# Adapter bias formed in PSUM for two batches, a warm-up that starts on other data, and a reordered first expert tile

## The chip, the cores and the metric

The kernel runs on one core of a Trainium2 chip. The metric is the device time of one execution in microseconds (us). Three runs of the kernel before took 608.75, 609.00 and 609.69 us, so the median is 609.00. The engines are named as in the profile: PE is TensorE (PEld its weight load), DVE is VectorE, ACT is ScalarE, POOL is GpSimd; SPq, ACTq and POOLq are the queues that issue DMAs.

## The reference

There are 16 batches of 256 tokens with 256 features, 8 adapter profiles, one shared expert and 8 routed experts of inner size 1024, of which each token uses the best two.

```
Wd, bd, Wu, bu, g, b = the adapter of this batch, picked by itok[batch]
z = relu(x @ Wd + bd)
y = x + z @ Wu + bu
n = (y - mean(y)) * rsqrt(var(y) + 1e-5) * g + b
probs = softmax(n @ gate_w + gate_b); the best 2 of 8, renormalised
out = x + n + mlp_shared(n) + sum over the 2 experts of weight * mlp_expert(n)
mlp(n) = gelu(n @ w1 + b1) @ w2 + b2
```

## The kernel before

One program holds five instruction streams, one for each engine, written out by hand and joined by semaphores. Nothing is scheduled by a tool: each engine runs its stream in the order in which the code emits it, and a wait holds up all that is behind it on that engine.

The work has three stages.

**Prologue.** Batches 0 and 1 go ahead of everything. For a batch `b` SyncE loads `x` turned (`xT`, two halves of 128 features by 256 tokens), the packed adapter weights (`wpk`: 256 columns of Wd, 256 of Wu, one of the lower bias), the upper bias copied to all partitions (`ups`) and gain and shift (`gbs`). `down(b)` multiplies on TensorE, `relu(b)` adds the lower bias and clips on ScalarE, `up(b)` multiplies by Wu into a PSUM bank, `u_of(b)`. On GpSimd, `xb(b)` adds `ups` to `x` in SBUF. On VectorE, `statistics(b)` adds that sum to the PSUM result and takes mean and variance; `first_gain(b)` and `first_shift(b)` finish the norm, with a square root on GpSimd (`root`) between them. `turn(b)` turns the result back by matmuls against the identity, and `high_turned`, `low_turned` split it into two f16 halves. Matmuls run on such pairs of halves. Beside this VectorE takes maxima of the small inputs (L906 to L912, `spread_maxima`, `row_scale`) that give the scale of the split, and the first shared weight unit is loaded, scaled and split (`unit_sums`, `unit_high`, `first_low`). `warm(n)` issues n matmuls whose result nothing reads; the first 14 wait for a memset of VectorE (`v_zpad`).

**Shared expert.** 32 steps, four for each pair of batches: `gemm1`, `gelu`, `high_h`, `low_h`, `gemm2`, with the norms of later batches between them. The rows of pair 2 and later reach TensorE by a DMA transpose (`turn_rows`); `gemm1(2, 0)` waits for it.

**Routed experts.** 39 tiles. For a tile, `select(n)` on VectorE works out the token weights from rows that a DMA brought (`xgm`); `split_h(n, c)` splits the gelu results of chunk c (of four); `weigh_bias` on GpSimd and `first_bias` on ScalarE use the weights of `select`; `expert_gemm2(n)` on TensorE waits for the last of the tile's splits (`ve_lo`) and runs behind `expert_gemm1(n + 1)`.

The stream of VectorE around the first tile is set by these lines:

```
for n in range(NX + 1):
    if n < NX:
        select(n)
        ...
        for c in range(4):
            split_h(n, c)
            ...
            if n == 0 and c == 0:
                shared_rows(B - 3)
```

and the start of TensorE's by these:

```
pe.wait_ge(v_zpad, 1)
warm(14)
...
down(0)
...
up(0)
down(1)
up(1)
warm(4)
turn(0)
```

## Time and profile before

| what | us |
|---|---|
| the three runs, median | 609.00 |
| the profiled execution | 608.44 |
| its span, first to last instruction | 606.7 |
| PE busy in the span | 593.5 (98%) |
| DVE busy | 491.7 (81%) |
| POOL busy | 400.2 (66%) |
| ACT busy | 388.0 (64%) |

The page names TensorE for 88% of the chain that ended last, VectorE for 5%, ScalarE for 3%. Those shares are means over the whole span. In the page's 40 slices of 15 us TensorE is at 7, 8, 9 and 9 tenths in the first four and at 8 again in the fifth, and from then on at 9 or more up to the last.

### The profile page before, as it was taken

The page shows a single profiled execution, that of the slowest core. Times are in us where ns is not written, and L with a number is a line of the kernel's source. Part 1 is how long each engine was busy: PE and PEld are TensorE (multiplying, and loading weights), DVE is VectorE, ACT ScalarE, POOL GpSimd, SP SyncE. Part 2 cuts the span into 40 slices and gives each one's busy share as a digit, 9 for nine tenths or more (in the row PEclk, how much of TensorE's full clock was granted, in tenths as well). Part 3 has the DMA queues.
Part 4 walks back from the last instruction along what each step waited for, and adds up shares of the span by engine and source line. Part 5 has one row for each costly group of instructions (what it writes and reads, how often), then busy time and mean ns, then how long its engine had stood idle before and what let it go on. Part 6 is the DMA issues. An engine that isn't in the chain of part 4 may idle for free.

```text
span 606.7 us, 16950 instructions
## 1 busy us (share of the span) xinstructions
PE 593.5 (98%) x5111; PEld 483.0 (80%) x5111; DVE 491.7 (81%) x1220; ACT 388.0 (64%) x666; POOL 400.2 (66%) x326
## 2 busy tenths in 40 slices
PE   7899899999999999999999999999999999999998
PEld 3556577677666678888888888888888899889987
DVE  4999868787878978798989898998987777887861
ACT  2696967776868876667776757676855544455530
POOL 4354868987756623959595957686867766666662
PEclk9999999999999999999999999999999999999999
DMA  8998979994666948789596747667344543343313
GB/s 278 341 210 240 197 153 301 217 279 113 150 132 203 289 113 221 127 151 151 111 143 133 152 121 132 135 131 141 56 70 92 91 67 61 65 69 57 40 24 88
DMA packets 120454, 88.67 MB, mean 146 GB/s; under 512 B 71474, under 2 KB 107570, under 8 KB 120114
## 3 DMA queue, kind: packets, MB, share of 16 engines
q1 hardware_dynamic: 102482, 64.83, 43.7%
q0 software_dynamic: 15600, 21.12, 20.4%
q10 hardware_dynamic: 2288, 1.64, 0.9%
q8 instruction: 48, 0.79, 0.5%
q14 instruction: 36, 0.29, 0.2%
HBM read 44.78 MB, written 25.99 MB: 117 GB/s over the span
## 4 chain that ended last, share of the span: by engine, by line
PE 88%; DVE 5%; ACT 3%; issue 2%; SPq 1%; DMA 1%; POOL 0%; ACTq 0%
PE Y L1640 31%; PE H L1602 30%; PE Y L1516 10%; PE H L1501 10%; PE U L1435 1%; PE Z L1424 1%; PE H L1526 1%; ACT hf L764 1%; PE H L1618 1%; SPq L383 1%; DVE wreg L977 1%; DMA xT<-wreg 1%; DVE wreg L974 1%; ACT wreg L698 1%; ACT wreg L755 0%
## 5 line engine op out<-in xcount | busy, mean ns | idle before, releaser
L834 ACT ACTIVATE hf<-H,prme 128x256 f32<-128x256 f32 (+1 forms) x312 | 150.3, 543 | 118.0 <-issue 98.1
L1602 PE MATMUL H<-xT,wreg 128*128 128x256 f16 (+1 forms) x1872 | 194.0, 263 | 0.4 <-issue 0.3
L1640 PE MATMUL Y<-wreg,hh 128*128 x1136 | 188.4, 273 | 0.6 <-DVE hl L1341 0.4
L664 POOL DMA_INDIRECT out_y<-xT,xgm x71 | 117.8, 1659 | 101.3 <-DVE xT L1368 73.0
L1602 PEld LDWEIGHTS H<-xT,wreg 128*128 x1872 | 169.2, 98 | 19.2 <-issue 1.6
L1640 PE MATMUL Y<-wreg,hl 128*128 x568 | 154.8, 273 | 0.0
L653 POOL TENSOR_SCALAR b2w<-b2t,wsel 128x256 f32<-128x256 f32 x71 | 109.6, 1842 | 22.5 <-DMA b2t<-in_b 12.5
L1640 PEld LDWEIGHTS Y<-wreg,hh 128*128 128x128 f16 x1136 | 110.9, 98 | 15.4 <-issue 1.5
L1341 DVE SCALAR_TENSOR_TENSOR hl<-hf,prme,hh 128x512 f16<-128x512 f32 (+1 forms) x156 | 114.6, 734 | 5.5
L1339 DVE TENSOR_SCALAR hh<-hf,prme 128x512 f16<-128x512 f32 (+1 forms) x156 | 93.4, 599 | 27.1 <-ACT hf L834 24.3
L1501 PE MATMUL H<-xT,wreg 128*128 128x512 f16 x384 | 89.1, 379 | 3.0 <-DMA xT<-wreg 1.9
L611 POOL DMA_INDIRECT xs_rows<-wreg x64 | 71.4, 1116 | 27.8 <-issue 17.1
L1516 PE MATMUL Y<-wreg,hh 128*128 128x256 f16 x448 | 74.9, 273 | 0.4 <-DVE hl L1246 0.4
L1501 PEld LDWEIGHTS H<-xT,wreg 128*128 128x128 f16 x384 | 36.4, 98 | 44.7 <-DMA xT<-wreg 2.3
L1516 PE MATMUL Y<-wreg,hl 128*128 128x256 f16 x224 | 61.1, 273 | 0.0
L1640 PEld LDWEIGHTS Y<-wreg,hl 128*128 128x128 f16 x568 | 55.6, 98 | 6.2
L764 ACT ACTIVATE hf<-H,prm 128x512 f32<-128x512 f32 x64 | 47.5, 771 | 14.8 <-PE H L1501 13.7
L1246 DVE SCALAR_TENSOR_TENSOR hl<-hf,prm,hh 128x1024 f16<-128x1024 f32 x32 | 41.3, 1291 | 16.5 <-ACT hh L772 16.2
L657 POOL TENSOR_TENSOR b2w<-b2w,xT 128x512 f32<-128x512 f32 (+1 forms) x39 | 51.9, 1331 | 3.3
L1516 PEld LDWEIGHTS Y<-wreg,hh 128*128 128x128 f16 x448 | 43.6, 98 | 11.6 <-DVE hl L1246 1.1
L1368 DVE SCALAR_TENSOR_TENSOR xT<-Y,wsel,b2w 128x256 f32<-128x256 f32 x71 | 31.3, 477 | 22.7 <-PE Y L1640 21.7
L755 ACT ACTIVATE wreg<-stage,sm 128x2048 f16<-128x2048 f32 x18 | 36.0, 1999 | 16.1 <-DVE prmr L967 12.4
(221 smaller groups left out, 652.6 us busy)
## 6 DMA issues: line engine op xcount, KB each, us to landing
stage<-in_w SPq DMA_DIRECT2D x17, 1024.0 KB, 6.0
b2t<-in_b SPq DMA_DIRECT2D x39, 128.0 KB, 3.0
wreg<-in_wpack SPq DMA_DIRECT2D x16, 256.5 KB, 4.8
wreg<-in_xt SPq DMA_DIRECT2D x16, 256.0 KB, 5.5
wreg<-in_vecs SPq DMA_DIRECT2D x16, 256.0 KB, 4.7
wreg<-wreg POOLq DMA_DIRECT2D x16, 256.0 KB, 6.4
out_y<-wreg SPq DMA_DIRECT2D x16, 256.0 KB, 5.7
wreg<-in_x SPq DMA_DIRECT2D x14, 256.0 KB, 6.8
```

Of the source, the lines that this page charges most:

```text
L611: pool.indirect_dma_start(xs_d, bass.IndirectOffsetOnAxis(pos[:, p % 3, i, q:q + 1], 0), xr[:, p % 3, i, 0:RH].bitcast(I32), None).then_in ...
L653: pool.tensor_scalar(b2w[:, n % 2, j, :], b2t[:, n % 3, :], wsel[:, n % 4, 0, j:j + 1], None, ALU.mult).then_inc(q_b2, 1)
L657: pool.tensor_tensor(w, w, b2f[:, 0:blocks(n), :], ALU.add).then_inc(q_b2, 1)
L664: pool.indirect_dma_start(out_rows, bass.IndirectOffsetOnAxis(xgm[:, n % 6, j, 3:4].bitcast(I32), 0), yo_of(n)[:, j, :], None, bounds_chec ...
L764: act.activation(hf[:, g % 4, :], H[g % 3][:, :], ACT.Gelu_apprx_tanh, bias=pr[:, c:c + 1], scale=pr[:, 8:9]).then_inc(a_g, 1)
L834: act.activation(hf[:, c, half * w:(half + 1) * w], H[c][:, half * w:(half + 1) * w], ACT.Gelu_apprx_tanh, bias=pr[:, ch:ch + 1], scale=pr ...
L1339: dve.tensor_scalar(he_of(n, hh)[:, dst], hf[:, c, 0:w], pr[:, 9:10], None, ALU.mult).then_inc(v_own, 1)
L1341: dve.scalar_tensor_tensor(he_of(n, hl)[:, dst], hf[:, c, 0:w], pr[:, 9:10], he_of(n, hh)[:, dst], ALU.mult, ALU.subtract).then_inc(ve_lo, 1)
L1501: m = pe.matmul(H[g % 3][:, :], wsh[:, 0, h, k * 1024 + c * P:k * 1024 + c * P + P], xp[:, a + k, :, :], start=n == 0, stop=n == 5)
L1516: m = pe.matmul(Y[b % 2][:, j % 2 * D:(j % 2 + 1) * D], hx[:, t % 2, c * 512 + j * P:c * 512 + (j + 1) * P], wsh[:, 1, h, c * D:(c + 1) * ...
L1602: m = pe.matmul(H[c][:, half * w:(half + 1) * w], we[:, bass.ds(e + h * 2048 + k * 1024 + col, P)], xp[:, a + k, 0:w], start=i == 0, stop= ...
L1640: m = pe.matmul(result(n, j), he_of(n, hx)[:, c * w + j * P:c * w + (j + 1) * P], we[:, bass.ds(e + 4096 + h * 2048 + c * D, D)], start=c ...
```

## The change

Three things are done.

1. For batches 0 and 1, `x` plus upper bias no longer comes from GpSimd. The packed weights get two more columns with the upper bias laid along the partitions (513 columns become 515), and ScalarE's new `bias_turned(b)` adds it to the turned `x` in two instructions. TensorE's new `add_x(b)` puts the sum into the PSUM bank of `up(b)` by four matmuls against the identity, and `up(b)` adds to it. `statistics(b)` and `first_gain(b)` then read PSUM, and the add on VectorE is gone for these two batches; so are `xb(0)` and `xb(1)` on GpSimd and the loads of `ups` for them. The plain `x` of these batches, now needed only by `residual`, is loaded later and on SyncE's queue, and the three small loads on ScalarE's queue stand first, gate weights ahead.
2. The first 14 `warm` matmuls take a tile of ones that GpSimd's first memset writes, where they took VectorE's zeros. Of the later ones, four ahead of `turn(0)` go, and six ahead of `turn(1)` become four.
3. On the first expert tile `select(0)` moves behind the splits of chunks 0 and 1, and `shared_rows(B - 3)` behind those of chunk 2.

```
@@ -354,12 +354,15 @@
             def load_xT(b):
                 if b >= 3:
                     sp.wait_ge(p_z, b - 2)
+                if b in (3, 4):
+                    sp.wait_ge(a_xs, 2 * (b - 2))
                 ...
             def load_adapter(b):
                 if b >= 3:
                     sp.wait_ge(p_up, b - 2)
-                    sp.wait_ge(q_xb, b - 2)
+                if b >= 5:
+                    sp.wait_ge(q_xb, b - 4)
@@ -454,7 +457,6 @@
             def load_first(b):
                 ...
-                sp.dma_start(ups[:, b, :], vecs[bass.ds(r, 1), 0:D].broadcast_to([P, D])).then_inc(d_up[b], 16)
@@ -474,6 +476,8 @@
             load_gb(3)
+            load_x(0)
+            load_x(1)
             load_x(4)
@@ -544,8 +548,8 @@
         def gpsimd_program(pool):
+            pool.memset(ones[:, :], 1.0).then_inc(q_set, 1)
             pool.memset(ident[:, :], 0.0).then_inc(q_set, 1)
-            pool.memset(ones[:, :], 1.0).then_inc(q_set, 1)
@@ -590,6 +594,8 @@
             def residual(b):
                 normed(pool, b)
+                if b < 2:
+                    pool.wait_ge(d_x[b], 16)
@@ -610,8 +616,6 @@
-            xb(0)
-            xb(1)
             root(0, 0, 2)
@@ -676,13 +680,18 @@
-            act.dma_start(acc_of(0), x[0].rearrange("(j p) d -> p j d", p=P)).then_inc(d_x[0], 16)
-            for dst, src in ((gnb_t[:, :], gnb.rearrange("t e (a c) -> (t e a) c", c=32)),
-                             (b1t[:, :, :], b1),
-                             (gw[:, :, :], gate_w.rearrange("(k p) e -> p k e", p=P))):
+            for dst, src in ((gw[:, :, :], gate_w.rearrange("(k p) e -> p k e", p=P)),
+                             (gnb_t[:, :], gnb.rearrange("t e (a c) -> (t e a) c", c=32)),
+                             (b1t[:, :, :], b1)):
                 ...
-            act.dma_start(acc_of(1), x[1].rearrange("(j p) d -> p j d", p=P)).then_inc(d_x[1], 16)
+            def bias_turned(b):
+                act.wait_ge(d_xT[b], 16)
+                act.wait_ge(d_wp[b], 16)
+                for k in range(2):
+                    act.activation(yb_of(b)[:, k * 256:(k + 1) * 256], xT[:, b, k * 256:(k + 1) * 256], ACT.Identity,
+                                   bias=wpk[:, b, 513 + k:514 + k]).then_inc(a_xs, 1)
@@ -771,7 +780,9 @@
+            bias_turned(0)
             relu(0)
+            bias_turned(1)
             relu(1)
             unit_sums(0)
             load_second()
@@ -969,10 +980,13 @@
             def statistics(b):
                 dve.wait_ge(p_up, b + 1)
-                dve.wait_ge(q_xb, b + 1)
                 y = yb_of(b)
-                dve.tensor_tensor(y, u_of(b)[:, :], y, ALU.add).then_inc(v_y, 1)
-                dve.wait_ge(v_y, b + 1)
+                if b < 2:
+                    y = u_of(b)
+                else:
+                    dve.wait_ge(q_xb, b - 1)
+                    dve.tensor_tensor(y, u_of(b)[:, :], y, ALU.add).then_inc(v_y, 1)
+                    dve.wait_ge(v_y, b + 1)
@@ -1007,13 +1021,14 @@
             def first_gain(b):
                 ...
-                    dve.scalar_tensor_tensor(y[:, j * D:(j + 1) * D], y[:, j * D:(j + 1) * D], mv[:, 0, i, 0:1], gbs[:, b, 0, :],
-                                             ALU.subtract, ALU.mult).then_inc(v_own, 1)
-                    next(own)
+                    t = dve.scalar_tensor_tensor(y[:, j * D:(j + 1) * D], u_of(b)[:, j * D:(j + 1) * D], mv[:, 0, i, 0:1], gbs[:, b, 0, :],
+                                                 ALU.subtract, ALU.mult)
+                t.then_inc(v_y, 1)
@@ -1380,7 +1395,8 @@
                 if n < NX:
-                    select(n)
+                    if n:
+                        select(n)
@@ -1393,7 +1409,9 @@
-                        if n == 0 and c == 0:
+                        if n == 0 and c == 1:
+                            select(0)
+                        if n == 0 and c == 2:
                             shared_rows(B - 3)
@@ -1425,6 +1443,14 @@
+            def add_x(b):
+                pe.wait_ge(a_xs, 2 * b + 2)
+                pe.wait_ge(q_ident, 1)
+                for j in range(2):
+                    for k in range(2):
+                        pe.matmul(u_of(b)[:, j * D + k * P:j * D + (k + 1) * P], yb_of(b)[:, k * 256 + j * P:k * 256 + (j + 1) * P], ident[:, :],
+                                  start=j == 0 and k == 0, stop=False, skip_group_check=True)
+
             def up(b):
                 ...
-                    t = pe.matmul(u_of(b)[:, j * D:(j + 1) * D], zT[:, b % 2, j * P:(j + 1) * P], wpk[:, b % 3, 256:512], start=True, stop=True)
+                    t = pe.matmul(u_of(b)[:, j * D:(j + 1) * D], zT[:, b % 2, j * P:(j + 1) * P], wpk[:, b % 3, 256:512],
+                                  start=b >= 2, stop=True, skip_group_check=b < 2)
@@ -1523,12 +1550,12 @@
             def warm(n):
                 for i in range(n):
-                    pe.matmul(H[0][:, :], zpad[:, 0, 0:P], zpad[:, 0, 0:512], start=True, stop=True)
+                    pe.matmul(H[0][:, :].rearrange("p (a b) -> p a b", a=4), ones[:, :], bc(ones[:, :].unsqueeze(1), [P, 4, P]), start=True, stop=True)
             ...
-            pe.wait_ge(v_zpad, 1)
+            pe.wait_ge(q_set, 1)
             warm(14)
@@ -1537,15 +1564,16 @@
+            add_x(0)
             up(0)
             down(1)
+            add_x(1)
             up(1)
-            warm(4)
             turn(0)
             unit_bound(0)
             down(2)
             up(2)
-            warm(6)
+            warm(4)
             turn(1)
```

On TensorE, the kernel before has this from its first matmul to `turn(0)` (L1424 is `down`, L1435 `up`, L1446 `turn`, L1526 `warm`, L1535 and L1539 the two matmuls that spread the maxima):

```order
L1526 MATMUL H<-wreg 128x512 x14
L1535 MATMUL H<-ident,wreg 12x128
L1424 MATMUL Z<-wreg 128x256 x2
L1539 MATMUL H<-wreg 128x12
L1435 MATMUL U<-wreg 128x256 x2
L1424 MATMUL H<-wreg 128x256 x2
L1435 MATMUL H<-wreg 128x256 x2
L1526 MATMUL H<-wreg 128x512 x4
L1446 MATMUL Y<-ident,wreg 128x128 x4
```

The changed kernel has there (L1442 `down`, L1451 `add_x`, L1461 `up`, L1473 `turn`, L1553 `warm`):

```order
L1553 MATMUL H<-wreg 128x512 x14
L1562 MATMUL H<-ident,wreg 12x128
L1442 MATMUL Z<-wreg 128x256 x2
L1566 MATMUL H<-wreg 128x12
L1451 MATMUL U<-ident,wreg 128x128 x4
L1461 MATMUL U<-wreg 128x256 x2
L1442 MATMUL H<-wreg 128x256 x2
L1451 MATMUL H<-ident,wreg 128x128 x4
L1461 MATMUL H<-wreg 128x256 x2
L1473 MATMUL Y<-ident,wreg 128x128 x4
```

Four matmuls of 128 columns stand ahead of each of the two `up`, and the four warm matmuls ahead of `turn(0)` are gone.

On VectorE, the first batch's norm stands like this before (L974 is the add of `statistics`, L977 and L981 the statistics, L1010 `first_gain`, L992 to L996 the root's refinement, L1019 `first_shift`):

```order
L872 RECIPROCAL sm<-sm 128x1
L974 TENSOR_TENSOR wreg<-U,wreg 128x512
L977 BN_STATS wreg<-wreg 128x6 x2
L981 BN_AGGR wreg<-wreg 128x2 x2
L987 TENSOR_SCALAR wreg<-wreg 128x2
L1010 SCALAR_TENSOR_TENSOR wreg<-wreg 128x256 x2
L992 SCALAR_TENSOR_TENSOR wreg<-wreg 128x2
L994 TENSOR_TENSOR wreg<-wreg 128x2
L996 SCALAR_TENSOR_TENSOR wreg<-wreg 128x2
L1019 SCALAR_TENSOR_TENSOR wreg<-wreg 128x256 x2
L974 TENSOR_TENSOR wreg<-H,wreg 128x512
```

And in the changed kernel (L991 and L995 the statistics, L1024 `first_gain`, L1034 `first_shift`):

```order
L883 RECIPROCAL sm<-sm 128x1
L991 BN_STATS wreg<-U 128x6 x2
L995 BN_AGGR wreg<-wreg 128x2 x2
L1001 TENSOR_SCALAR wreg<-wreg 128x2
L1024 SCALAR_TENSOR_TENSOR wreg<-U,wreg 128x256 x2
L1006 SCALAR_TENSOR_TENSOR wreg<-wreg 128x2
L1008 TENSOR_TENSOR wreg<-wreg 128x2
L1010 SCALAR_TENSOR_TENSOR wreg<-wreg 128x2
L1034 SCALAR_TENSOR_TENSOR wreg<-wreg 128x256 x2
L991 BN_STATS wreg<-H 128x6 x2
```

The add is gone, and statistics and gain read the PSUM banks U and H.

On VectorE at the first expert tile, before (L1352 to L1358 are `select`, L1339 and L1341 `split_h`, L1254 `shared_rows`):

```order
L1352 TENSOR_SCALAR wsel<-xgm,prme 128x2
L1354 SCALAR_TENSOR_TENSOR wsel<-xgm,prme 128x2
L1356 TENSOR_TENSOR wsel<-wsel,xgm 128x2
L1358 TENSOR_SCALAR wsel<-wsel,prme 128x2
L1339 TENSOR_SCALAR hh<-hf,prme 128x512
L1341 SCALAR_TENSOR_TENSOR hl<-hf,prme,hh 128x512
L1254 SCALAR_TENSOR_TENSOR wreg<-Y,prm,wreg 128x512
L1339 TENSOR_SCALAR hh<-hf,prme 128x512
L1341 SCALAR_TENSOR_TENSOR hl<-hf,prme,hh 128x512
L1339 TENSOR_SCALAR hh<-hf,prme 128x512
L1341 SCALAR_TENSOR_TENSOR hl<-hf,prme,hh 128x512
```

And in the changed kernel (L1367 to L1373 are `select`, L1354 and L1356 `split_h`, L1269 `shared_rows`):

```order
L1354 TENSOR_SCALAR hh<-hf,prme 128x512
L1356 SCALAR_TENSOR_TENSOR hl<-hf,prme,hh 128x512
L1354 TENSOR_SCALAR hh<-hf,prme 128x512
L1356 SCALAR_TENSOR_TENSOR hl<-hf,prme,hh 128x512
L1367 TENSOR_SCALAR wsel<-xgm,prme 128x2
L1369 SCALAR_TENSOR_TENSOR wsel<-xgm,prme 128x2
L1371 TENSOR_TENSOR wsel<-wsel,xgm 128x2
L1373 TENSOR_SCALAR wsel<-wsel,prme 128x2
L1354 TENSOR_SCALAR hh<-hf,prme 128x512
L1356 SCALAR_TENSOR_TENSOR hl<-hf,prme,hh 128x512
L1269 SCALAR_TENSOR_TENSOR wreg<-Y,prm,wreg 128x512
```

The four instructions of `select(0)` went behind two splits, and `shared_rows` behind three.

## Rows read from the trace of the kernel before

**Rows 1.** Windows: busy us per engine (instructions), granted clock, DMA share, GB/s.

```profile
8.00:16.00 8.00, 5.54 (x23) 3.57 (x24) 6.85 (x23) 2.95 (x4) 3.42 (x3) 1.00 1.04 365
...
80.00:216.00 136.00, 136.00 (x1000) 93.19 (x999) 108.84 (x365) 102.55 (x128) 99.87 (x93) 1.00 0.77 200
```

**Rows 2.** Timeline: start us, us, engine, line, operation, count [idle before, releaser].

```profile
73.00 2.76 PE L1501 MATMUL H<-xT,wreg 128*128 128x512 f16 x12 [1.92 <-DMA xT<-wreg]
```

**Rows 3.** Timeline of the first 16 us.

```profile
0.81 0.20 POOL L547 MEMSET ident<- 128x128 f32 x1 [0.29 <-POOLq L1692]
...
1.66 6.01 PE L1526 MATMUL H<-wreg 128*128 128x512 f16 x14 [1.66 <-DVE wreg L896]
...
3.01 0.35 SPq L456 DMA_DIRECT2D wreg<-in_wpack  x1
...
6.70 0.23 DVE L906 TENSOR_REDUCE wreg<-b1t 128x9 f32<-128x72 f32 x1 [4.94 <-DMA wreg<-in_gate_w]
...
7.94 1.13 PE L1424 MATMUL Z<-wreg 128*128 128x256 f32 x4
...
8.34 1.26 POOL L579 TENSOR_TENSOR wreg<-wreg 128x512 f32<-128x512 f32 x1 [4.00 <-DMA wreg<-in_vecs]
8.34 1.28 DVE L921 TENSOR_SCALAR wreg<-ident,sm 12x12 f32<-12x12 f32 x1
...
9.11 0.47 ACT L691 ACTIVATE wreg<-Z,wreg 128x256 f32<-128x256 f32 x1 [4.02 <-PE Z L1424]
...
9.68 0.39 PE L1539 MATMUL H<-wreg 12*128 12x12 f32 x2 [0.61 <-DVE wreg L921]
...
9.99 1.13 PE L1435 MATMUL U<-wreg 128*128 128x256 f32 x4
...
10.64 0.21 DVE L931 TENSOR_SCALAR sm<-mxa 128x1 f32<-128x1 f32 x1
...
11.34 0.69 DVE L974 TENSOR_TENSOR wreg<-U,wreg 128x512 f32<-128x512 f32 x1
...
12.07 0.75 DVE L977 BATCH_NORM_STATS2 wreg<-wreg 128x6 f32<-128x256 f32 x2
...
13.80 1.91 ACT L743 ACTIVATE wreg<-stage 128x2048 f16<-128x2048 f32 x1 [1.30 <-DMA stage<-in_w]
```

**Rows 4.** Timeline from 16 to 42 us.

```profile
15.70 0.68 DVE L974 TENSOR_TENSOR wreg<-H,wreg 128x512 f32<-128x512 f32 x1
...
15.83 1.16 PE L1446 MATMUL Y<-ident,wreg 128*128 128x128 f32 x8 [1.29 <-DVE wreg L1019]
...
19.30 2.00 ACT L755 ACTIVATE wreg<-stage,sm 128x2048 f16<-128x2048 f32 x1 [0.82 <-DVE sm L872]
...
19.50 1.46 PE L1526 MATMUL H<-wreg 128*128 128x512 f16 x6
...
20.80 1.05 PE L1446 MATMUL Y<-ident,wreg 128*128 128x128 f32 x8
...
21.89 0.69 ACT L703 ACTIVATE xT<-Y,sm 128x512 f16<-128x512 f32 x1 [0.58 <-PE Y L1446]
...
23.41 1.47 PE L1501 MATMUL H<-xT,wreg 128*128 128x512 f16 x6 [0.70 <-DVE xT L1026]
...
25.78 1.91 ACT L743 ACTIVATE wreg<-stage 128x2048 f16<-128x2048 f32 x1 [2.55 <-DMA stage<-in_w]
...
32.79 2.07 ACT L698 ACTIVATE wreg<-wreg 128x256 f32<-128x256 f32 x4 [0.71 <-DVE wreg L1002]
```

**Rows 5.** Timeline at the first expert tile, 216 to 236 us.

```profile
220.72 0.23 DVE L1352 TENSOR_SCALAR wsel<-xgm,prme 128x2 f32<-128x2 f32 x1 [1.31 <-DMA xgm<-xs_rows]
...
225.63 1.58 POOL L657 TENSOR_TENSOR b2w<-b2w,xT 128x512 f32<-128x512 f32 x1
...
226.00 1.49 DVE L1339 TENSOR_SCALAR hh<-hf,prme 128x512 f16<-128x512 f32 x1
...
228.42 0.41 PE L1640 MATMUL Y<-wreg,hh 128*128 x2 [0.45 <-DVE hl L1341]
```

12 lines of the change are left out of this document (7 added, 5 removed).

## The prediction

> **What bounds the kernel now.** I read the busy windows first, then the waits of TensorE, then the timeline wherever TensorE stands still. In the windows TensorE is busy for all of the 136 us from 80 to 216, but for only 5.54 of the 8 us from 8 to 16, while VectorE has 6.85 [rows 1]. So a gain must come from a place where TensorE waits. There are three. One is the prologue up to the first `gemm1`, at 23.41 [rows 4]. One is `gemm1(2, 0)` at 73.00, which stood 1.92 us for the DMA transpose of pair 2 [rows 2]. That transpose ends the chain of waits, which runs from the prologue over VectorE and ScalarE. What the prologue loses or gains is therefore handed on to 73 us as long as this chain moves as a whole, and from there on TensorE is the bound and keeps it. The third place is the first expert tile, where `gemm2(0)` stood 0.45 us for the last split [rows 5].
>
> In the prologue the chain goes: 14 warm matmuls from 1.66, ended by 7.67; `down(0)` at 7.94; VectorE's L921 from 8.34 to 9.62, which should be tiny (12x12) and took 1.28 because GpSimd's `xb(0)` ran over the very same stretch; the spreading matmul L1539 behind it at 9.68; `up(0)` at 9.99; then VectorE's add at 11.34 and the statistics at 12.07 [rows 3].
>
> **The start of TensorE.** The warm matmuls will wait for GpSimd's first memset, which stood at 0.81 for 0.20 [rows 3]: start about 1.05, not 1.66, and with the same 6.01 us the end is 7.06. The maxima must be there by then. Before, they waited for the gate weights until 6.70 [rows 3]; the three small loads now stand one or two places further up their queue with no load of `x` among them, so I cost them at nothing. If they came no earlier, the matmul behind the warm ones would start about 0.2 later than I say.
>
> **down(0) and L921.** A small matmul of the kind of L1539 (0.39) follows, so `down(0)` starts at 7.45 and ends at 8.58 (1.13), if its weights are there. They were issued at 3.01 and landed at 7.94, 4.9 us later [rows 3]. Of what shared the DMA engines then, `x(1)` (262 KB) and the broadcast `ups(0)` (131 KB) are gone. The bounds are no change (7.94) and soon enough (7.45); I take the second. L921 starts 0.67 behind the warm matmuls, at 7.73, and with `xb(0)` gone takes what the like L931 takes, 0.21, not 1.28. So it is no longer waited for, and L1539 follows `down(0)`: 8.58 to 8.97.
>
> **What is added.** `bias_turned` is four ScalarE instructions of 128x256; four such (L698) took 2.07, so 1.04 for a batch [rows 4]. The first two lie in the 4.02 us that ScalarE waited ahead of `relu(0)` at 9.11 [rows 3], if the weights are there by about 7.5; without that cover `add_x(0)` would be late by up to 1.04. `add_x` is four matmuls against the identity, like `turn`, which took 1.05 and 1.16 [rows 4]. It stands on the path: 8.97 to 10.02, then `up(0)` 1.13 to 11.15. The old path had `up(0)` done at 11.12, but VectorE then needed the add (0.69) and reached the statistics at 12.07. Now they start at about 11.15, which is 0.9 sooner. `row_scale` (from 10.07 to 11.34 before) ends by 10.24 and does not hold them. That statistics and gain read PSUM no row shows; the add with a PSUM operand takes 0.69 for 512 columns and the statistics from SBUF 0.75 for two times 256 [rows 3], so I bound it by a tenth to either side and take nothing.
>
> **The second batch.** From the first statistics to the second add were 3.63 us (12.07 to 15.70) [rows 3, 4]. That puts the second batch at 14.78, and its add (0.68, to 16.38) is gone as well: 1.6 sooner. `up(1)` must be ready: 11.15 plus `down` 1.13, `add_x` 1.05, `up` 1.13 is 14.46, so it is, with 0.3 to spare. VectorE then frees `unit_high(0)`, 19.30 before, at 17.7. It ends at 19.7, and `first_low(0)` follows.
>
> **To the first gemm1.** Now TensorE's side is the late one. `turn(0)` follows the first norm, 0.92 sooner than 15.83, so the warm matmuls ahead of `turn(1)`, at 19.50 before, start at 18.58; four at 1.46 / 6 = 0.24 instead of six save 0.49. `turn(1)` starts at 20.80 - 0.92 - 0.49 = 19.39, and `high_turned(1)` (21.89 before), the last `low_turned` and `gemm1` move by the same 1.41 [rows 4]: `gemm1` at 22.0 instead of 23.41.
>
> **Is it kept up to 73 us?** ScalarE is the engine that could fail to follow. Its `unit_sums(1)` waited for a load until 25.78, and only 0.71 us are idle between there and `norm(1)` at 32.79 [rows 4]. That load is issued behind `unit_sums(0)`, which waited for its own data until 13.80 [rows 3]. Now SyncE's queue has 262 KB less in front (`ups` of two batches) and issues sooner, and ScalarE is free when `relu(1)` is done, about 12.8: 1.0 sooner. With the 0.71 to spare ScalarE can follow by 1.7, more than the 1.41. The DMA engines are full, 365 GB/s and a share of 1.04 from 8 to 16 us [rows 1]; `x(0)` and `x(1)` go behind the loads up to `gbs(3)` and ahead of `x(4)`, `x(5)` and the weights of batch 4. Those 524 KB are 1.4 us at that rate, but they are bytes that left the first microseconds, so what lands in the twenties lands about when it did. `residual(0)`, which now waits for `x(0)`, has as its cover `first_low(0)`, done about 21.0, and two adds of 1.26 [rows 3] that stand ahead of it on GpSimd; were `x(0)` later than 23.5, `root(1)` behind it would be late. I keep the whole 1.4.
>
> **The first expert tile.** `select(0)` started at 220.72 after waiting 1.31 for a DMA, with all four splits behind it; the last split's first half stood from 226.00 for 1.49 us, beside GpSimd's L657 until 227.21 [rows 5]. With two splits in the wait, the last one should be done about two microseconds sooner and `gemm2(0)` not wait. The ends are 0.45 saved, and 0.4 lost if ScalarE, which needs `select` for its bias before its last gelu, is late by the four small instructions (0.84 at 0.23 or less each) less the 0.45. GpSimd may also block the later split again. I take 0.4 saved.
>
> **The sum.** The profiled execution took 608.44 (span 606.7). 608.44 - 1.41 - 0.4 = 606.6. It stands 0.56 below the median of the runs, 609.0; on that scale the forecast is 607.2.
>
> **The rule on the clock.** The granted clock is written as 1.00 throughout [rows 1], yet the 14 first matmuls took 6.01 / 14 = 0.43 us each [rows 3] and the six later ones 0.24 for the same shape [rows 4]: 1.2 GHz, then 2.4 GHz, with `down(0)` at 7.94 at the fast level. The Trainium skill (TensorE: Matmul & The Clock Gate, "What's actually happening") says that the slow clock is the default and only activity releases it, and that the moment differs from run to run. The rows agree on slow first, fast later; one trace cannot show the other half. By that rule starting sooner need not end the slow stretch sooner, and idle time where the four warm matmuls were could bring it back; both are rivals below, priced from rows.
>
> **Rivals.**
> - *The weights of batch 0 land no earlier* (7.94). For it: 4.9 us from issue, while the engines were loaded. Against: two of the loads beside it are gone. It takes 7.94 - 7.45 = 0.5 from the gain: 607.7.
> - *ScalarE's second weight load still lands at 25.78.* For it: full DMA engines. Against: it is issued about 1.0 sooner. The gain up to 73 us shrinks to the 0.71: 609.0 - 0.7 - 0.4 = 607.9.
> - *The clock rises after the warm matmuls have ended.* `down(0)` and L1539 then run at 0.43 / 0.24 = 1.77 of their time: (1.13 + 0.39) x 0.77 = 1.2 lost, 608.4. For it: all 14 ran slow. Against: 6 us of matmuls are issued as before.
> - *Slower: the clock falls in the gap ahead of `turn(0)`*, where the four warm matmuls stood. `turn`, `down`, `up`, four warm ones and `turn(1)` (1.16 + 1.13 + 1.13 + 0.97 + 1.05 = 5.4) then take 4.2 more; `gemm1` starts at 26.2, 2.8 later than before: 609.0 + 2.8 - 0.4 = 611.4. It decides once the loss passes 1.8 us. Against: before, TensorE stood 1.29 us ahead of `turn(0)` [rows 4] and stayed fast; now the gap is 14.46 to 14.78.
> - *The prologue's gain is lost before 73 us*, the transposes landing when they did: 608.6. Against: they hang on the chain, not on a clock time.
> - *More gain*: the clock rises while the warm matmuls run and the last four take 0.24: about 0.75 more, 606.4.
>
> **How the numbers follow.** Forecast 0.50; weights 0.15; ScalarE's load 0.10; clock late 0.08; more gain 0.07; lost before 73 us 0.05; clock falls 0.05. The likeliest is 607.2. Runs within 0.2% of 609.0 (607.8 to 610.2) count as no change, about what a measurement of this kernel can tell. Faster: nearly all of the forecast (0.47), more gain (0.07), over half of the weights (0.09), a part of the load (0.03): 0.66. Slower: the falling clock and a little for the unforeseen: 0.07. Same: 0.27. The range goes from the further gain to the case lost before 73 us: 605.9 to 608.6.
>
> **What would show it.** Right: warm matmuls from about 1.05; L921's successor near 0.2 us; the first statistics near 11.15 and the second near 14.8; `gemm1` near 22.0; its third pair near 71.6 with the wait of about 1.9 still there; no wait of `gemm2(0)` at the first tile. Wrong: `down(0)` waiting for its weights, `add_x(0)` waiting for ScalarE, matmuls of 0.43 us per 512 columns behind `turn(0)`, or a wait of TensorE ahead of 73 us that has grown by what the prologue saved.

## The result, and the profile after

The changed kernel took 605.69 us (median of 8 runs) beside 608.73 (8 runs) of the kernel before: ratio 0.995, 95% interval 0.9933 to 0.9966, so 3.0 us faster. My forecast was 1.8 us faster and a time of 607.2, with a range whose fast end was 605.9: the direction was right, the size was not. The profiled execution took 604.14 us, span 602.4.

The timeline of the first 16 us of the kernel after (start us, us, engine, line, operation [idle before, releaser]), to be laid beside [rows 3]:

```profile
1.06 5.23 PE L1553 MATMUL H<-wreg 128*128 128x512 f16 x14 [1.06 <-POOL wreg L551]
...
3.02 0.36 SPq L459 DMA_DIRECT2D wreg<-in_wpack  x1
...
6.08 1.28 ACT L693 ACT_TABLE_LOAD   x1 [6.08 <-DMA wreg<-in_wpack]
...
6.54 1.13 PE L1442 MATMUL Z<-wreg 128*128 128x256 f32 x4
...
6.96 0.22 DVE L932 TENSOR_SCALAR wreg<-ident,sm 12x12 f32<-12x12 f32 x1
7.38 0.91 ACT L693 ACTIVATE wreg<-wreg 128x256 f32<-128x256 f32 x2
...
8.34 1.16 PE L1451 MATMUL U<-ident,wreg 128*128 128x128 f32 x8 [0.34 <-ACT wreg L693]
...
10.40 0.77 DVE L991 BATCH_NORM_STATS2 wreg<-U 128x6 f32<-128x256 f32 x2 [1.04 <-PE U L1461]
...
11.40 0.39 ACTq L681 DMA_DIRECT2D stage<-in_w  x1
...
13.88 0.76 DVE L991 BATCH_NORM_STATS2 wreg<-H 128x6 f32<-128x256 f32 x2
14.02 1.16 PE L1473 MATMUL Y<-ident,wreg 128*128 128x128 f32 x8 [1.04 <-DVE wreg L1034]
```

The warm matmuls end at 6.29 and not at the 7.06 that I worked out, the weights of batch 0 are there by 6.08 and the statistics start at 10.40, where I said 11.15. New is what ScalarE does: the load of its activation table stands behind the wait for those weights, 1.28 us, and makes `add_x(0)` wait 0.34. In the kernel before it ran at 3.81, ahead of the wait of `relu(0)`, and held nothing. The next rows, from 16 to 34 us, answer to [rows 4]:

```profile
18.46 0.36 SPq L367 DMA_DIRECT2D wreg<-in_wpack  x1
...
21.18 1.47 PE L1528 MATMUL H<-xT,wreg 128*128 128x512 f16 x6 [0.70 <-DVE xT L1041]
...
23.06 1.91 ACT L752 ACTIVATE wreg<-stage 128x2048 f16<-128x2048 f32 x1 [2.07 <-DMA stage<-in_w]
...
27.17 1.13 PE L1442 MATMUL Z<-wreg 128*128 128x256 f32 x4 [2.37 <-DMA wreg<-in_wpack]
...
29.27 2.06 ACT L707 ACTIVATE wreg<-wreg 128x256 f32<-128x256 f32 x4
```

The first `gemm1` comes 2.2 sooner than in [rows 4], ScalarE's `unit_sums(1)` (`L752`) 2.7 sooner, and its `norm(1)` (`L707`, before L698), which finishes the norm of batches 2 and 3, 3.5 sooner. And there is a wait that no step of mine held: `down(4)` stands 2.37 us for the weights of batch 4, issued at 18.46. Before, it ran at 27.16 without a wait. Then `gemm1(2, 0)`, for [rows 2], and the first expert tile, for [rows 5] (TensorE, VectorE, TensorE):

```profile
69.34 2.76 PE L1528 MATMUL H<-xT,wreg 128*128 128x512 f16 x12 [0.77 <-DMA xT<-wreg]
```

```profile
218.80 0.22 DVE L1367 TENSOR_SCALAR wsel<-xgm,prme 128x2 f32<-128x2 f32 x1
...
222.16 1.63 DVE L1356 SCALAR_TENSOR_TENSOR hl<-hf,prme,hh 128x512 f16<-128x512 f32 x1
```

```profile
224.25 0.41 PE L1668 MATMUL Y<-wreg,hh 128*128 x2
```

`gemm1(2, 0)` starts 3.7 sooner and waits 0.77 where it waited 1.92; `select(0)` no longer waits for its rows; `gemm2(0)` has no wait. The last split was still slowed to 1.63 beside GpSimd, but now there was room for it.

### The profile page after: what moved, and what is told of

Read it like the earlier page. It is cut to its first block, busy times and chain, and to the rows that moved or that the text cites. A ratio compares the mean times of both kernels' runs of the same rounds, so it can differ in the third digit from the quotient of the medians.

```text
span 602.4 us, 16968 instructions
## 1 busy us (share of the span) xinstructions
PE 591.5 (98%) x5121; PEld 484.5 (80%) x5121; DVE 492.3 (82%) x1218; ACT 389.5 (65%) x670; POOL 399.8 (66%) x324
## 4 chain that ended last, share of the span: by engine, by line
PE 88%; DMA 4%; DVE 3%; ACT 3%; issue 1%; SPq 1%; POOL 0%; ACTq 0%; DVEq 0%
PE Y L1668 31%; PE H L1630 31%; PE H L1528 10%; PE Y L1543 9%; DMA wreg<-in_wpack 2%; PE U L1461 2%; PE Z L1442 2%; DMA stage<-in_w 1%; PE H L1646 1%; ACT hf L773 1%; SPq L386 1%; ACT hh L781 1%; PE Y L1473 1%; DMA xT<-wreg 1%; PE U L1646 0%
## 5 line engine op out<-in xcount | busy, mean ns | idle before, releaser
L668 POOL DMA_INDIRECT out_y<-xT,xgm x71 | 121.9, 1717 | 98.3 <-DVE xT L1383 52.3
L657 POOL TENSOR_SCALAR b2w<-b2t,wsel 128x256 f32<-128x256 f32 x71 | 104.8, 1734 | 22.8 <-DMA b2t<-in_b 13.1
L1356 DVE SCALAR_TENSOR_TENSOR hl<-hf,prme,hh 128x512 f16<-128x512 f32 (+1 forms) x156 | 115.3, 739 | 5.5
L1354 DVE TENSOR_SCALAR hh<-hf,prme 128x512 f16<-128x512 f32 (+1 forms) x156 | 89.6, 574 | 25.0 <-ACT hf L845 23.3
L661 POOL TENSOR_TENSOR b2w<-b2w,xT 128x512 f32<-128x512 f32 (+1 forms) x39 | 54.8, 1404 | 3.2
L1261 DVE SCALAR_TENSOR_TENSOR hl<-hf,prm,hh 128x1024 f16<-128x1024 f32 x32 | 44.5, 1390 | 14.2 <-ACT hh L781 14.0
L773 ACT ACTIVATE hf<-H,prm 128x512 f32<-128x512 f32 x64 | 47.3, 771 | 13.6 <-PE H L1528 13.3
```

Source lines behind the costliest of these rows:

```text
L657: pool.tensor_scalar(b2w[:, n % 2, j, :], b2t[:, n % 3, :], wsel[:, n % 4, 0, j:j + 1], None, ALU.mult).then_inc(q_b2, 1)
L661: pool.tensor_tensor(w, w, b2f[:, 0:blocks(n), :], ALU.add).then_inc(q_b2, 1)
L668: pool.indirect_dma_start(out_rows, bass.IndirectOffsetOnAxis(xgm[:, n % 6, j, 3:4].bitcast(I32), 0), yo_of(n)[:, j, :], None, bounds_chec ...
L773: act.activation(hf[:, g % 4, :], H[g % 3][:, :], ACT.Gelu_apprx_tanh, bias=pr[:, c:c + 1], scale=pr[:, 8:9]).then_inc(a_g, 1)
L1354: dve.tensor_scalar(he_of(n, hh)[:, dst], hf[:, c, 0:w], pr[:, 9:10], None, ALU.mult).then_inc(v_own, 1)
L1356: dve.scalar_tensor_tensor(he_of(n, hl)[:, dst], hf[:, c, 0:w], pr[:, 9:10], he_of(n, hh)[:, dst], ALU.mult, ALU.subtract).then_inc(ve_lo, 1)
```

## The experiments

Eighteen experiments, four of them one of the two kernels unchanged, ran in five sets, each set on one chip with its own runs of the kernel before. The medians of before in the sets were 608.71 (e1 to e4), 607.66 (e5, e6, e9, e11), 608.28 (e7, e8, e10, e12), 607.69 (e13 to e16) and 607.60 (e17, e18). The ratio is to the kernel before of the same set. All other columns are from one profile each, starts in us with the wait of TensorE in brackets; "behind xgm" is the start of the first `gemm2(0)` less the issue of the load of its rows by SyncE, with the wait for the last split in brackets.

| kernel | median | ratio, 95% | first gemm1 | unit_sums(1) | norm(1) | down(4) [wait] | gemm1(2,0) [wait] | behind xgm [wait] |
|---|---|---|---|---|---|---|---|---|
| before | 608.73 | | 23.41 | 25.78 | 32.79 | 27.16 | 73.00 [1.92] | 9.93 [0.45] |
| e3 before | 607.99 | 0.9975-1.0005 | 23.13 | 25.08 | 32.51 | 26.72 | 72.66 [1.85] | 10.24 [0.96] |
| e6 warm only | 608.37 | 0.9988-1.0022 | 23.06 | 25.62 | 32.44 | 26.99 [0.30] | 72.49 [1.75] | 10.00 [0.98] |
| e18 early w2 | 608.00 | 0.9991-1.0019 | 23.00 | 25.12 | 31.32 | 27.78 [1.16] | 71.68 [1.77] | 9.70 [0.61] |
| e11 tile only | 608.23 | 0.9984-1.0012 | 22.48 | 25.63 | 31.84 | 27.20 [1.10] | 72.65 [2.51] | 9.31 |
| e13 tile only | 606.56 | 0.9963-0.9995 | 23.18 | 25.11 | 32.56 | 26.64 | 73.14 [2.27] | 9.22 |
| e1 old tile | 609.03 | 0.9985-1.0020 | 21.18 | 23.40 | 29.61 | 27.36 [2.55] | 69.62 [0.85] | 11.13 [2.02] |
| e5 PSUM only | 607.66 | 0.9967-1.0001 | 22.29 | 23.55 | 30.18 | 27.78 [1.86] | 69.98 [0.78] | 11.37 [2.23] |
| after | 605.69 | 0.9933-0.9966 | 21.18 | 23.06 | 29.27 | 27.17 [2.37] | 69.34 [0.77] | 9.25 |
| e4 after | 606.97 | 0.9960-0.9990 | 21.17 | 23.22 | 29.43 | 27.39 [2.60] | 70.08 [1.03] | 9.22 |
| e12 after | 606.15 | 0.9953-0.9984 | 21.31 | 23.75 | 29.95 | 27.52 [2.58] | 70.25 [0.68] | 8.98 |
| e16 after | 605.56 | 0.9948-0.9982 | 21.34 | 23.00 | 29.36 | 27.03 [2.07] | 69.21 [0.78] | 9.25 |
| e2 old warm | 605.46 | 0.9932-0.9967 | 21.54 | 23.14 | 29.57 | 27.16 [1.99] | 69.57 [1.00] | 9.27 |
| e9 table | 605.51 | 0.9939-0.9973 | 21.63 | 23.23 | 29.65 | 27.26 [2.01] | 71.54 [1.19] | 9.19 |
| e8 weights | 605.80 | 0.9946-0.9976 | 21.06 | 23.50 | 29.70 | 25.44 [0.75] | 70.39 [1.06] | 9.03 |
| e10 both | 605.46 | 0.9933-0.9967 | 20.51 | 23.66 | 29.87 | 25.82 [1.69] | 70.83 [1.35] | 9.01 |
| e7 x first | 605.00 | 0.9940-0.9970 | 22.52 | 24.43 | 30.64 | 25.98 | 69.84 [0.69] | 9.12 |
| e14 x, table | 605.26 | 0.9945-0.9983 | 21.62 | 24.15 | 30.62 | 25.82 [0.58] | 70.20 [1.26] | 9.30 |
| e15 warm 20 | 605.51 | 0.9948-0.9983 | 22.78 | 23.89 | 30.82 | 27.33 [0.93] | 70.32 [0.89] | 9.26 |
| e17 late w2 | 606.01 | 0.9960-0.9988 | 21.54 | 24.24 | 30.45 | 27.09 [1.93] | 70.91 [0.73] | 9.23 |

### How big is the gain: e4, e12, e16, and e3

The changed kernel and the kernel before, unchanged.

> The changed kernel once more, unchanged. Theory A: the warm matmuls again take another time than 5.23 (up to 6.0, and gemm1(0, 0) then starts later by up to 0.8 than 21.18), the transposes something from 7.4 to 8.6. Theory B: 5.23 and 7.45 again, within 0.1. By both its median is 2 to 4 us below the kernel before.

> The changed kernel once more, unchanged, as the measure of the three runs beside it. Theory A (its time from execution to execution hangs on where TensorE stands for two microseconds or more, at down(4) and at gemm1(2,0), and on whether the granted clock falls behind that): median 605 to 607, down(4) waiting 1.9 to 2.6 for the weights of batch 4, which land at 27.1 to 27.5 whatever the warm matmuls did, and the first gemm1 at 21.18 or later by as much as the warm matmuls end behind 6.6. Theory B (the first median, 605.69, was a lucky draw and the gain is the 1.8 that I predicted): median 606.8 to 607.5, and the same profile.

> The changed kernel, unchanged, as the measure of the three beside it. Theory A: median 605.7 to 607.0, that is 1.5 to 3.0 below the kernel before in the same set; down(4) waits 1.9 to 2.6 and its weights land at 27.1 to 27.5; gemm2(0) of the first tile starts 9.0 to 9.3 us behind the issue of the first tile's rows, with no wait for a split. Theory B (the first result was only chance): less than 1.5 below the kernel before.

> The kernel before once more, unchanged, to see what differs from one execution to the next. In its first profile the 14 warm matmuls took 6.01 us (all at 1.2 GHz) and the four DMA transposes of pair 2 took 8.60 us from the first issue (64.40) to gemm1(2, 0) (73.00); the changed kernel had 5.23 and 7.45. Theory A (these two differ by chance from execution to execution): the second profile has other values, for the warm matmuls anywhere from 3.4 to 6.0 and for the transposes possibly near 7.5. Theory B (the change made both shorter): again 6.0 and about 8.6. By both the time against itself is 0 within about 1 us.

The gain in the four sets was 3.0, 1.7, 2.1 and 2.1 us; e3 lay 0.7 beside the other runs of the same kernel in its set, which is what such a median can be off. The 44 executions of the changed kernel reach from 603.83 to 609.15. So the size of the gain is near 2, and the first set was its largest draw.

Part of that scatter can be named. For each run the mean granted clock is on record, and it is 1.000 or 0.999, or else 0.997 or 0.994. The five profiles in which the clock falls in the middle of the work (e1, e5, e9, e11, e17; last section) are just the five profiled runs at 0.997. So this number tells of each run whether the clock fell. It did in 24 of the 44 runs of the changed kernel, with a median of 606.8 there and 605.2 in the other 20, and in 42 of the 154 runs of the kernel before in the five sets, with 609.7 there and 607.6 in the others. Between runs without a fall the gain is 2.3; the changed kernel falls twice as often and loses a part of it.

### The parts alone: e1, e5, e11, e13

In e1 the first tile's order is undone in the changed kernel; e11 and e13 do it alone in the kernel before. The same lines change both ways:

```
-                    if n:
-                        select(n)
+                    select(n)
...
-                        if n == 0 and c == 1:
-                            select(0)
-                        if n == 0 and c == 2:
+                        if n == 0 and c == 0:
                             shared_rows(B - 3)
```

> The changed kernel with the first expert tile in the old order. If the order was worth what the profiles show, gemm2(0) of the first tile waits again for the last split, 0.45 us, and the median is 0.4 to 0.5 above the changed kernel's. If the wait was only moved (the weights of select late on ScalarE and GpSimd), there is no wait elsewhere to be seen and the median is the same within 0.2.

> Only the third part is done on the kernel before: select(0) behind the splits of chunks 0 and 1, shared_rows(B-3) behind those of chunk 2; the prologue is the old one. Theory A (the old order hangs on when the rows of the first tile land, and costs about 1 to 2 us in most executions, of which the profile before happened to show a cheap one with 0.45): gemm2(0) waits for nothing, and the median lies 1.0 to 2.0 below the kernel before. Theory B (the 0.4 us that I predicted is what it is worth): the median lies 0.2 to 0.5 below. In both the first gemm1 stays at 23.1 to 23.4.

> The kernel before with the new order of the first tile alone, a second time; its first profile had a wait of 2.51 at gemm1(2,0) with the granted clock at 0.66 behind it. Theory A (the order of the tile is worth its wait of 0.45 to 1.0 there, and more only where TensorE comes to the tile sooner, as in the changed kernel): gemm2(0) 9.0 to 9.4 behind the issue of the first tile's rows and no wait; median 0.2 to 1.0 below the kernel before. Theory B (on the old prologue the order is worth nothing, as its first median said): median within 0.2 of the kernel before, with a wait elsewhere that takes the place of the one removed.

In e5 the tile, the start of the warm matmuls (as in e2 below, with the memsets) and their counts are all undone, so that the PSUM part with its loads is left:

```
-            pe.wait_ge(q_set, 1)
+            pe.wait_ge(v_zpad, 1)
             warm(14)
...
+            warm(4)
             turn(0)
...
-            warm(4)
+            warm(6)
             turn(1)
```

> Only the first part is done (bias, x and adapter in PSUM, with its loads): the old tile order, the old start of the warm matmuls and the old warm(4) and warm(6) between the adapters' matmuls. Theory A (the PSUM part alone carries nearly all of the 2.2 us of the prologue): the first gemm1 at 21.9 to 22.2, that is 1.2 or more sooner than 23.41, the later transposes' wait near 1.0, and the first tile's gemm2 waiting 0.4 to 2.0 us; median 1.0 to 2.0 below the kernel before. Theory B (the three parts add up as I predicted, so that the early warm start and the fewer warm matmuls are 0.6 and 0.5 of the 1.4): the first gemm1 at 22.5 to 23.1 and the median less than 0.8 below.

In the medians the new prologue without the new tile gained nothing: 609.03 beside 608.71 (e1) and 607.66 beside 607.66 (e5). The new tile without the new prologue gained nothing in e11 and 1.1 in e13. Both together gained 1.7 to 3.0. The terms do not add up, and the profiles show a reason. The waits from 200 to 232 us of e1 (us in total, times, longest), followed by the windows of e1 and of e5 (busy per engine, then granted clock, DMA share, GB/s):

```profile
DVE wsel L1367 <- DMA xgm<-xs_rows: 2.9, 1, 2.9
...
PE Y L1665 <- DVE hl L1356: 2.0, 1, 2.0
```

```profile
228.00:232.00 4.00, 4.00 (x26) 3.01 (x25) 3.86 (x8) 3.52 (x8) 0.00 (x0) 0.65 1.20 311
```

```profile
228.00:232.00 4.00, 3.45 (x17) 2.49 (x18) 3.82 (x10) 3.44 (x6) 0.00 (x0) 0.59 1.06 341
```

With the new prologue and the old tile, VectorE stands 2.9 (e5: 3.5) for the rows of the first tile with the splits behind it, TensorE stands 2.0 (e5: 2.23) for the last split, and then the granted clock falls to 0.65 and 0.59. In the old kernel these were 1.31 and 0.45 [rows 5], 1.79 and 0.96 in e3. Followed through one execution of e1 against the profile of before: 3.4 sooner at `gemm1(2, 0)`, 2.4 sooner at the issue of the tile's rows (216.12 and 218.49), 1.2 sooner at `gemm2(0)`, 0.3 later at the end (608.70 and 608.44). So the tile took 1.2 of the 3.7 that were lost, the clock behind it 1.5, and 1.0 was gone before. In the column "behind xgm" all 14 profiles with the new order stand at 8.98 to 9.31, those with the old order at 9.70 to 10.24 on the old prologue and at 11.13 and 11.37 on the new one. So the order is worth some 0.8 at the tile before and about 2 after, the clock not counted.

The clock fell in 8 of the 12 runs of e1 and in 5 of the 12 of e5. In the runs without a fall e1 has 607.3 beside 608.1 of its set's before, and e5 606.6 beside 607.6: there some 0.8 to 1.0 of the new prologue is kept with the old tile too. It fell in 8 of 12 runs of e11 and in one of 12 of e13, which are the same kernel; that is part of what lies between their medians. e5 also tells the parts of the prologue apart: the PSUM part with its loads, alone, has `gemm1(2, 0)` at 69.98 in its profile, so nearly all of the gain up to there is its own.

### The warm matmuls: e2, e6

e2 puts the old start back into the changed kernel, and the order of GpSimd's memsets with it; e6 does the new start alone in the kernel before, by the same lines the other way.

```
-                    pe.matmul(H[0][:, :].rearrange("p (a b) -> p a b", a=4), ones[:, :], bc(ones[:, :].unsqueeze(1), [P, 4, P]), start=True, stop=True)
+                    pe.matmul(H[0][:, :], zpad[:, 0, 0:P], zpad[:, 0, 0:512], start=True, stop=True)
...
-            pe.wait_ge(q_set, 1)
+            pe.wait_ge(v_zpad, 1)
             warm(14)
```

> The changed kernel with the first warm matmuls on VectorE's zeros again, so that they start at 1.66. Theory A (the clock's rise does not hang on when the warm matmuls start): all 14 then end 0.6 later at most or not later at all, by where the rise falls; gemm1(0, 0) at 21.2 to 22.6. Theory B (the clock rises a fixed time after the first warm matmul): the end of the warm matmuls is 0.6 later than in the changed kernel (6.9), and so is gemm1(0, 0) (21.8). By both the median is 0 to 0.6 above that of the changed kernel.

> Only the start of TensorE is changed on the kernel before: ones are GpSimd's first memset, the 14 warm matmuls read them and start about 1.06 where they started at 1.66. Theory A (the old prologue is held by the landing of batch 0's weights, by GpSimd's adds and by VectorE, not by the end of the warm matmuls): down(0) at 7.7 or later, the first gemm1 at 23.0 to 23.4, and the median within 0.5 of the kernel before. Theory B (the warm matmuls are on the path, as I predicted): down(0) at 7.3 to 7.5, the first gemm1 at 22.5 to 22.8 and the median 0.5 to 0.8 below.

Neither shows a gain from the early start: with the old start e2 has 605.46 (six runs, none with a fall of the clock) beside 606.97 of e4 in the same set, and with the new one e6 has 608.37 beside 607.66 of its before. In e6 the spreading matmul behind the warm ones waited 0.96 us for VectorE's maxima of the late gate weights, so the early end was not used.

### What holds the prologue, and down(4): e9, e8, e10, e7, e14

e9 adds a small activation ahead, so that the table is loaded early; e8 loads the weights of batch 4 ahead of `x(4)`, `x(5)`; e10 does both; e7 puts the loads of `x(0)`, `x(1)` back on ScalarE's queue at the start; e14 is e7 with e9.

```
+            act.wait_ge(q_set, 4)
+            act.activation(part(1), half[:, 0:1], ACT.Identity)
             bias_turned(0)
```

```
-            load_x(4)
-            load_x(5)
             load_xT(4)
             load_adapter(4)
+            load_x(4)
+            load_x(5)
```

```
-            load_x(0)
-            load_x(1)
...
+            act.dma_start(acc_of(0), x[0].rearrange("(j p) d -> p j d", p=P)).then_inc(d_x[0], 16)
             for dst, src in ((gw[:, :, :], gate_w.rearrange("(k p) e -> p k e", p=P)),
...
+            act.dma_start(acc_of(1), x[1].rearrange("(j p) d -> p j d", p=P)).then_inc(d_x[1], 16)
```

> The changed kernel, with one more ScalarE activation of 128x1 ahead of bias_turned(0) that waits only for GpSimd's memsets, so that the load of the activation table (1.28 us, which stood behind the wait for batch 0's weights, at 6.08) is over before the weights land. Theory A (that load is what holds the new prologue): bias_turned(0) starts at 6.1 to 6.3 and not 7.38, add_x(0) no longer waits for ScalarE's 0.34, and the first gemm1 comes 0.3 sooner or more, at 20.9 or below, with the median 0.2 to 0.8 below that of the changed kernel. Theory B (warm matmuls, the spreading matmul behind them and down(0) set add_x(0) anyway): add_x(0) moves by less than 0.1 and the first gemm1 stays at 21.1 to 21.2.

> The changed kernel with the loads of xT and weights of batch 4 ahead of those of x(4) and x(5) on SyncE's queue. Theory A (the 8.7 us that the weights of batch 4 take from issue, 18.46 to 27.12, are the time of the 524 KB of x(4) and x(5) and of x(0) and x(1) ahead of them, and down(4)'s wait for them is what holds the new kernel up to 73 us): the weights land 1.5 to 3 us sooner, down(4) waits less than 0.8, gemm1(2,0) starts 0.5 to 1.5 sooner than in the changed kernel (below 69.3), and the median is 0.4 to 1.5 lower. Theory B (VectorE and ScalarE stand right behind that wait, or the adds of batch 4 and 5 on GpSimd now wait for x): the wait goes, but gemm1(2,0) stays at 69.3 to 70.1 or is later, and the median is within 0.4 of the changed kernel's.

> The changed kernel with the early small ScalarE activation (table loaded before the weights land) and with the loads of batch 4's xT and weights ahead of x(4) and x(5). Theory A (the table load holds the chain up to 21.18, and the weights of batch 4 hold the one from 27 to 73 us): the first gemm1 at 20.85 where the 14 warm matmuls take 5.4 or less (later by what they take more), down(4) waiting less than 0.8, gemm1(2,0) at 68.0 to 69.2, median 0.6 to 1.8 below the changed kernel's. Theory B (another chain is right behind both): gemm1(2,0) at 69.3 or later and the median within 0.4 of the changed kernel's.

> The changed kernel with one piece of the change undone: the plain x of batches 0 and 1 is loaded by ScalarE's queue at the very start again, not by SyncE's queue behind gbs(3). Theory A (these 524 KB only change places: at the start they delay the weights of batch 0, in the middle those of batch 4): the weights of batch 0 land at 7 or later where they landed at 6.0, the first gemm1 comes at 22 or later, the weights of batch 4 land by 26 and down(4) waits less than 0.8; gemm1(2,0) at 69.3 to 71; median 0 to 1.5 above the changed kernel's. Theory B (the weights' landing does not hang on x): batch 0's weights land at 6.0 to 6.5, the first gemm1 at 21.2 to 21.6, and the median is that of the changed kernel or lower.

> The changed kernel with x of batches 0 and 1 loaded by ScalarE's queue at the start again and with the small activation that loads the table early: the candidate for a version better than both. Theory A (with x loaded early the weights of batch 4 are no longer late, so down(4) does not stand and the clock cannot fall behind it; the table load, which stood behind the weights of batch 0 at 7.42, is out of the way): the first gemm1 at 21.5 to 22.0, no wait at down(4) over 0.8, gemm1(2,0) at 69.0 to 69.9, median 604.3 to 605.5 and 0.5 to 1.5 below the changed kernel's. Theory B (from 27 us on something else holds, as VectorE, ScalarE or the transposes): the first gemm1 as in A, gemm1(2,0) at 69.8 to 70.8, and a median within 0.4 of the changed kernel's.

Each did its local work. With the table early (e10) the first `gemm1` came at 20.51, though a part of that is from warm matmuls that took 4.79; with the weights of batch 4 early (e8) they landed 2.1 sooner than in e12; with `x` first (e7) the weights of batch 0 landed at 7.42, the first `gemm1` slipped to 22.52, and `down(4)` did not stand. And none of it arrived at 73 us: `gemm1(2, 0)` was at 69.84 to 70.83 in e7, e8, e10 and e14, no sooner than the 69.21 to 70.25 of the changed kernel itself. That is what theory B of e8 and e10 said of this place; e10's median, 0.69 below e12's, would fit theory A, but the intervals overlap. e9 could not decide its question in the profile, since the warm matmuls took 6.09 us there. The lowest median of all is that of e7, 605.00, with 605.54 as its highest of nine runs, but beside e12's 606.15 the intervals overlap: a version better than the changed kernel is not shown.

What these four did change is how often the clock fell: in 3 of their 45 runs, and in 12 of the 24 of the unchanged kernel in the same two sets (e12, e16). In their profiles `down(4)` stands 0 to 1.69 us, in those of the changed kernel 2.07 to 2.60. Their medians, 605.00 to 605.80, are about that of the changed kernel's runs without a fall, 605.2. So, as far as these medians tell, what they are better by is the falls that they avoid.

e9's profile shows something else, in its timeline and windows from 26 us:

```profile
27.26 1.93 PE L1444 MATMUL Z<-wreg 128*128 128x256 f32 x4 [2.01 <-DMA wreg<-in_wpack]
```

```profile
28.00:32.00 4.00, 4.00 (x14) 1.86 (x14) 3.78 (x10) 3.92 (x7) 2.07 (x2) 0.64 1.08 266
```

The same four matmuls took 1.13 in the changed kernel; here TensorE stood 2.01 ahead of them and the clock was 0.64 afterwards.

### Is the first gemm1 what is kept: e15, e17, e18

```
-            warm(14)
+            warm(20)
```

> The changed kernel with 20 warm matmuls at the start where it has 14: the prologue is made later by some 1.1 to 1.4 us on purpose, so the first gemm1 comes at 22.2 to 22.7 where it came at 21.18 to 21.31. Theory A (from 27 us on the weights of batch 4 hold the changed kernel, and the scatter of the last rows holds the first expert tile, so the last microsecond of the prologue's gain is not on the path): the wait of down(4) shrinks by what the prologue loses, to 1.0 to 1.5, gemm1(2,0) stays at 69.3 to 70.4 and the median is within 0.5 of the changed kernel's. Theory B (what the prologue loses or gains is handed on to 73 us and kept, as I predicted): gemm1(2,0) at 70.5 to 71.6 and the median 0.8 to 1.4 higher.

The lines of TensorE in e15, from 24 to 29 and from 69 to 73 us:

```profile
27.33 1.13 PE L1442 MATMUL Z<-wreg 128*128 128x256 f32 x4 [0.93 <-DMA wreg<-in_wpack]
```

```profile
70.32 2.76 PE L1528 MATMUL H<-xT,wreg 128*128 128x512 f16 x12 [0.89 <-DMA xT<-wreg]
```

The first `gemm1` was 1.44 later than in e16, `down(4)` waited 0.93 where it waited 2.07, and the median was 605.51 beside 605.56: theory A. In this one profile `gemm1(2, 0)` was 1.1 later than in e16, but level with e12's 70.25. So in the median the last 1.4 us of the prologue's gain are worth nothing. That they are off the path is not shown by it: with the shorter stand the clock fell in 3 of the 12 runs, in e16 in 5 of 12, and in the runs without a fall e15 has 605.4 (nine) and e16 604.5 (seven).

Then the load of the second shared weight unit, alone:

```
             unit_sums(0)
+            act.wait_ge(a_sum, 1)
             load_second()
```

```
+            load_second()
             unit_sums(0)
-            load_second()
```

> The changed kernel with one thing put back to where it stood before: the load of the second shared weight unit, which ScalarE's queue issued at 11.4 in the changed kernel and at 13.3 to 13.8 in the kernel before, waits for the end of unit_sums(0) and so is issued at about 13.6. Nothing else on ScalarE waits longer. The first gemm1 should stay at 21.1 to 21.4. Theory A (what is kept up to 73 us is not the first gemm1 but ScalarE's own chain, which starts again when that unit lands for unit_sums(1), at 23.0 to 23.8 in the changed kernel and 25.1 to 25.8 before): unit_sums(1) at 24.8 to 25.8, gemm1(2,0) at 71.2 to 72.5 where it was 69.2 to 70.3, and a median 0.8 to 2.0 above the changed kernel's 605.6 to 607.0. Theory B (TensorE's side, the first gemm1 and down(4), sets it): unit_sums(1) late by 1 to 2 us, but gemm1(2,0) at 69.2 to 70.4 and the median unchanged.

> The kernel before with that same load put ahead of unit_sums(0) on ScalarE's queue, so that it no longer waits for the first unit to land: issued at about 12.1 where it was 13.3 to 13.8. The first gemm1 should stay at 23.1 to 23.4 (later by what the warm matmuls take more). Theory A (the landing of this unit sets ScalarE's chain and what is kept up to 73 us): unit_sums(1) at 23.8 to 24.7 where it was 25.1 to 25.8, gemm1(2,0) at 71.2 to 72.2 where it was 72.5 to 73.1, and a median 0.4 to 1.3 below the kernel before. Theory B (it does not): gemm1(2,0) at 72.4 to 73.2 and the median within 0.3.

The issue moved as meant (14.01 in e17, 11.69 in e18), the landing much less: the load took 10.2 us in e17 and 13.4 in e18. In e17 `unit_sums(1)` came at 24.24, `norm(1)` at 30.45 and `gemm1(2, 0)` at 70.91, later than in the changed kernel but between the two theories' ranges, and the clock fell behind `down(4)` (0.67 from 28 to 32 us) and has a part in it. In e18 `unit_sums(1)` did not move (25.12; e3 and e13 have 25.08 and 25.11), and yet `norm(1)` came at 31.32 and `gemm1(2, 0)` at 71.68. What moved there was VectorE's first small step for `norm(1)`, L992, here in the kernel before and in e18:

```profile
30.94 1.23 DVE L992 SCALAR_TENSOR_TENSOR wreg<-wreg 128x4 f32<-128x4 f32 x1
```

```profile
30.53 0.16 DVE L992 SCALAR_TENSOR_TENSOR wreg<-wreg 128x4 f32<-128x4 f32 x1
```

Before, in e3, e6 and e13 it took 1.23 us and ended with an add of GpSimd (30.89 to 32.15 before), and `norm(1)` waited 0.51 to 1.14 for VectorE. In e11 and e18, whose add began later, and in all 14 profiles with the new prologue it took 0.16 or 0.17. It is the collision of L921 once more [rows 3]. Beside e3, e18 has the first `gemm1` and `unit_sums(1)` within 0.13, `norm(1)` 1.2 sooner and `gemm1(2, 0)` 1.0 sooner. The medians, 606.01 and 608.00 beside 607.60 of before, decide nothing.

## Why the prediction was wrong

**The step that failed** is the one that handed the gain of the first `gemm1` on to 73 us, as 1.41, and said that from there on TensorE keeps it. Both halves were wrong: the gain at 73 us was 3.1, and behind it the gain was not safe.

*Up to 73 us.* I kept 1.41 there, and it was 3.1: 72.66 and 73.00 in the two profiles of the kernel before (mean 72.83), 69.34, 70.08, 70.25 and 69.21 in the four of the changed one (mean 69.72). The first `gemm1` alone does not set it: e11 and e7 have it at 22.48 and 22.52, and reach `gemm1(2, 0)` at 72.65 and 69.84. What goes with it best is ScalarE's `norm(1)`: from there to `gemm1(2, 0)` it is 39.2 to 41.0 us in 19 of the 20 profiles (41.9 in e9, with its lower clock), while from the first `gemm1` it is anything from 47.3 to 50.3. I had seen that place: `unit_sums(1)` was my rival that would cap the gain, "about 1.0 sooner" plus 0.71 to spare [rows 4]. It was mis-sized. The first unit landed early enough that its `unit_sums(0)` ran at 11.63 and not at 13.80 [rows 3], the second was issued at 11.40 and not at 13.81, and landed 2.7 sooner. The other 0.8 of the 3.5 by which `norm(1)` came sooner is its wait for VectorE, gone with the collision of L992 and GpSimd's add, of which the prediction had nothing. e18 speaks for the way from `norm(1)` to 73 us and e17, with a fallen clock in it, for the landing; with one profile each this is argued, not proved.

*From 73 us on.* The gain was not safe there. The first tile was a second gate, and in the sum it stood as a term of its own, 0.4, read off one execution; the order is worth 0.8 there on the old prologue and about 2 on the new one. e1 and e5 have the prologue's gain at 73 us and have lost it by the end, ahead of the tile, at it and by the clock behind it. There are two more places that the prediction did not have. From 188 to 218 us TensorE stands 0.25 to 1.31 us in 12 of the 14 profiles with the new prologue, and 0.23 at most in the six with the old one. And the clock falls more often. Only from `gemm2(0)` of the first tile on is a gain kept: from there to the end of the span it is 377.9 to 378.3 us in 18 of the 20 profiles, and 379.8 and 379.9 in e1 and e5, where the clock fell right there.

**Other terms.** The first `gemm1` was itself 0.7 to 0.8 sooner than my 22.0 in the four profiles of the changed kernel. Some 0.4 of that is in my sum, which laid the rows of TensorE end to end where they overlap by about 0.1 each: in e17 the warm matmuls end at 7.06, as I said, and yet the statistics start at 10.75 and not at 11.15. The rest is shorter warm matmuls. They start at 1.06, as said, but the 6.01 us were no constant: with 14 of them the profiles here have 4.79 to 6.13. The Trainium skill (TensorE: Matmul & The Clock Gate, "What's actually happening") says that the moment at which the clock rises is different from run to run; these rows agree. So the part of the early prologue that came from a 5.23 in this profile was chance, and it was a rival of mine (more gain) with 0.07.

The cover of `bias_turned` was worked out without the table load; `add_x(0)` was late by 0.34 of the 1.04 that I had named. The load's 1.28 is what the Trainium skill (ScalarE: Activation LUTs, "What ACT_TABLE_LOAD costs") states; where it stands in the stream was what mattered.

I said that what lands in the twenties lands about when it did. The second unit did not, as told above. The weights of batch 4 did: `down(4)` got them at 27.0 to 27.5, and TensorE came to it at 27.16 before. The consequence I missed: a TensorE that is there 2.4 us sooner stands.

**What came as said.** L921's successor took 0.22; the statistics from PSUM took 0.77 and 0.76 where those from SBUF took 0.75 [rows 3]; from the first to the second statistics it was 3.48, said 3.63; the four warm matmuls ahead of `turn(0)` could go, with `turn(0)` at 1.16 as before; `gemm2(0)` does not wait. Slower by a falling clock ahead of `turn(0)` did not come.

**How much of the miss is which.** Of the 1.5 us between 607.2 and 605.69, 0.27 is the base (609.0 from three runs, 608.73 from eight). The mean gain over four sets is 2.26, so 0.8 is the draw of the first set, and 0.46 is left for the model. That the sum came so near is no merit: too little gain at 73 us and too little worth of the tile stood against losses behind 73 us that it did not hold: the stands ahead of the tile, and a clock that fell twice as often.

**Open.** Why the rows of the first tile landed 3.5 and 3.9 us behind their issue in e1 and e5, and 2.2 to 2.5 in the old kernel, no run settles. Nor what in the chain from `norm(1)` to 73 us differs by up to 1.8 us, nor why the clock fell in 8 of 12 runs of e11 and in one of e13.

## What to carry to other kernels

A gain early in a kernel is worth what the next gates let through: list every later place where the slow engine waits, for each what it would wait for if it came sooner, and add terms only where no gate lies between them. A wait read from one execution is one draw; take such a place from several executions, or bound it by how far its two sides can shift. To see whether a gain is on the path, delay it (six more warm matmuls), and compare runs of the same granted clock: the delay may also shorten a stand behind which the clock falls.

## What the runs showed of the hardware

The granted clock can fall in the middle of the work when TensorE stands. It did behind stands of 1.93 (e17), 2.01 (e9), 2.02 (e1), 2.23 (e5) and 2.51 us (e11), to 0.57 or 0.58 over the four us from the next matmul, and it did not, among others, behind 1.99 (e2), 2.07 (e16), 2.37 (after), 2.58 (e12) and 2.60 (e4). The stand's length alone does not tell. In e9 it cost 0.8 on the four matmuls of `down(4)` and 0.9 on the twelve behind them (3.63 for 2.76), in e11 1.7 on the twelve of `gemm1(2, 0)` (4.45 for 2.76). So a new wait of two microseconds can cost more than its own length: runs of the changed kernel with a fall have a median 1.6 above those without.

A load that was issued 2.6 us later (e17: 14.01 for 11.40) landed only 1.2 later, and one issued 1.6 or 1.7 sooner (e18 beside e13 and e3) no sooner. The DMA engines were full there, with a share of 1.07 from 24 to 28 us in the changed kernel's profile; which of the other transfers held it, no run tells.
